# Edges of layers 0 and 1: load order, row shifts, a weight split and output banks

## What was changed

In layer 0: VectorE shifts and scales all of the last eight rows (gamma, beta), where it took every other of them; the loads for mamba are issued behind the load of the last row of x instead of three slots earlier; the low parts of the output weights are computed by GpSimd, not VectorE; ScalarE issues its three loads and the function table behind its first splits, and takes the query's bias ahead of the split of the output weights; in the last batch it normalises three rows, squares one, and normalises the fourth. In layer 1, the last odd rows of the projection go to the query's bank.

```diff
 def by_vector(i):
-    return i > DRAIN and (i - DRAIN) % 2 == 1
+    return i >= DRAIN
...
 # scalar_program, layer 0: ahead of, then behind the first four splits
-e.dma_start(bo[:], ...); e.dma_start(gamma[:], ...); e.dma_start(beta[:], ...)
-e.preload_act_table_set("natural_log_exp_and_others")
 for k in range(KT):
     split_x(k)
     e.activation(wq[0][:, k, :], raw["wq"][:, k, :], ACT.Copy, scale=HD0 ** -0.5)...
+e.dma_start(bo[:], ...); e.dma_start(gamma[:], ...); e.dma_start(beta[:], ...)
+e.preload_act_table_set("natural_log_exp_and_others")
...
-if t < KT: wait wo_loaded[t]; wo[0] = Copy(raw wo)      # ahead of qt
 if t < SLOTS: ... qt = Identity(ps[QUERY], bias=bq)
+if t < KT: wait wo_loaded[t]; wo[0] = Copy(raw wo)      # behind qt
-if 0 <= t - NORM < SLOTS:
+if 0 <= t - NORM < SLOTS - TQ:
     normalise(t - NORM)
+if t - NORM == SLOTS - TQ:
+    for q in range(TQ - 1):
+        normalise(SLOTS - TQ + q)
 if DRAIN <= t - SQUARE < SLOTS:
     square(t - SQUARE)
+if t - NORM == SLOTS - TQ:
+    normalise(SLOTS - 1)
...
 # vector_program, layer 0
-    if t < KT:
-        split_weight("wo", t, wo, wo_high, wo_low, 1.0)
...
 # gpsimd_program, layer 0, behind split_x(KT + t)
+    if t < KT:
+        w.wait_ge(wo_high, t)
+        e.tensor_tensor(wo[1][:, t, :], raw["wo"][:, t, :], wo[0][:, t, :].bitcast(F32), ALU.subtract).then_inc(wo_low.sem, 1)
...
 # sync_program, layer 0
-    if t == SLOTS:
+    if 0 <= t - PROJECT + 3 < SLOTS:
+        ... load the row t - PROJECT + 3 of x
+    if t == SLOTS + PROJECT - 4:
         ... load rinv, y, unit matrices, Win
-    if 0 <= t - PROJECT + 3 < SLOTS:
-        ... load the row t - PROJECT + 3 of x
...
 # layer 1
+def out_bank(i):
+    return QU if i > SLOTS - 8 and i % 2 else OU
 def project(i):
-    w.wait_ge(out_ready, i - 1)
+    w.wait_ge(out_ready, i - 1 if out_bank(i - 1) == out_bank(i) else i - 2)
+    if out_bank(i) == QU:
+        w.wait_ge(q_ready, SLOTS - 1)
     for k in range(KT):
-        done = mm3(e, ps[:, OU, :], ...)
+        done = mm3(e, ps[:, out_bank(i), :], ...)
```

More of the change, by code:

```diff
@@ L360, in by_vector @@
         def by_vector(i):
-            return i > DRAIN and (i - DRAIN) % 2 == 1
+            return i >= DRAIN
         def shifted_at(i):
             if by_vector(i):
-                return late_shifted, (i - DRAIN) // 2
-            return shifted, sum(not by_vector(j) for j in range(i))
+                return late_shifted, i - DRAIN
+            return shifted, i
         def out_bank(i):
@@ L433, in scalar_program @@
             w = Waiter(e)
-            e.dma_start(bo[:], spread(a["bo0"])).then_inc(bo_loaded.sem, 16)
-            e.dma_start(gamma[:], spread(a["gamma0"])).then_inc(gamma_loaded.sem, 16)
-            e.dma_start(beta[:], spread(a["beta0"])).then_inc(beta_loaded.sem, 16)
-            e.preload_act_table_set("natural_log_exp_and_others")
             def split_x(i):
@@ L475, in scalar_program @@
                 e.activation(wq[0][:, k, :], raw["wq"][:, k, :], ACT.Copy, scale=HD0 ** -0.5).then_inc(wq_high.sem, 1)
+            e.dma_start(bo[:], spread(a["bo0"])).then_inc(bo_loaded.sem, 16)
+            e.dma_start(gamma[:], spread(a["gamma0"])).then_inc(gamma_loaded.sem, 16)
+            e.dma_start(beta[:], spread(a["beta0"])).then_inc(beta_loaded.sem, 16)
+            e.preload_act_table_set("natural_log_exp_and_others")
             for t in range(END):
@@ L483, in scalar_program @@
                     split_x(KT + t)
-                if t < KT:
-                    w.wait_ge(wo_loaded[t])
-                    e.activation(wo[0][:, t, :], raw["wo"][:, t, :], ACT.Copy, scale=1.0).then_inc(wo_high.sem, 1)
                 if t < SLOTS:
@@ L491, in scalar_program @@
                     e.activation(qt[:, t % QR, :], ps[:, QUERY, :], ACT.Identity, bias=bq[:, t % KT:t % KT + 1]).then_inc(q_ready.sem, 1)
-                if 0 <= t - NORM < SLOTS:
+                if t < KT:
+                    w.wait_ge(wo_loaded[t])
+                    e.activation(wo[0][:, t, :], raw["wo"][:, t, :], ACT.Copy, scale=1.0).then_inc(wo_high.sem, 1)
+                if 0 <= t - NORM < SLOTS - TQ:
                     normalise(t - NORM)
+                if t - NORM == SLOTS - TQ:
+                    for q in range(TQ - 1):
+                        normalise(SLOTS - TQ + q)
                 if DRAIN <= t - SQUARE < SLOTS:
                     square(t - SQUARE)
+                if t - NORM == SLOTS - TQ:
+                    normalise(SLOTS - 1)
                 if 0 <= t - ROOT < SLOTS and (t - ROOT) % TQ == TQ - 1:
@@ L516, in vector_program, with split_weight @@
             w = Waiter(e)
[L518 to L521, removed]
+            def split_weight(k):
+                w.wait_ge(wq_high, k)
+                e.scalar_tensor_tensor(out=wq[1][:, k, :], in0=raw["wq"][:, k, :], scalar=HD0 ** -0.5, in1=wq[0][:, k, :].bitcast(F32),
+                                       op0=ALU.mult, op1=ALU.subtract).then_inc(wq_low.sem, 1)
             def mask_factor(b):
@@ L552, in vector_program @@
             for k in range(KT):
-                split_weight("wq", k, wq, wq_high, wq_low, HD0 ** -0.5)
+                split_weight(k)
             w.wait_ge(bq_loaded)
@@ L582, in vector_program @@
                     e.tensor_tensor(y[:, i % YR, :], y[:, i % YR, :], gamma[:], ALU.mult).then_inc(late_scaled.sem, 1)
-                    w.wait_ge(late_scaled, (i - DRAIN) // 2)
+                    w.wait_ge(late_scaled, i - DRAIN)
                     e.tensor_tensor(y[:, i % YR, :], y[:, i % YR, :], beta[:], ALU.add).then_inc(late_shifted.sem, 1)
@@ L630, in gpsimd_program @@
                     e.tensor_tensor(y[:, i % YR, :], y[:, i % YR, :], gamma[:], ALU.mult).then_inc(scaled.sem, 1)
-                    w.wait_ge(scaled, shifted_at(i)[1])
+                    w.wait_ge(scaled, i)
                     e.tensor_tensor(y[:, i % YR, :], y[:, i % YR, :], beta[:], ALU.add).then_inc(shifted.sem, 1)
@@ L695, in sync_program @@
                         e.dma_start(place, a[name].rearrange("(n a) -> n a", a=1)).then_inc(constants_loaded.sem, 16)
-                if t == SLOTS:
+                if 0 <= t - PROJECT + 3 < SLOTS:
+                    i = t - PROJECT + 3
+                    b, q = divmod(i, TQ)
+                    w.wait_ge(summed, i - XR)
+                    e.dma_start(xb[:, i % XR, :], a["x"][b, q * P:(q + 1) * P, :]).then_inc(x_loaded[i % XR].sem, 16)
+                if t == SLOTS + PROJECT - 4:
                     w.wait_ge(q_summed, last(rows - 1))
@@ L1529, in project @@
                 w.wait_ge(c_low, last(b))
-                w.wait_ge(out_ready, i - 1)
+                w.wait_ge(out_ready, i - 1 if out_bank(i - 1) == out_bank(i) else i - 2)
+                if out_bank(i) == QU:
+                    w.wait_ge(q_ready, SLOTS - 1)
                 for k in range(KT):
-                    done = mm3(e, ps[:, OU, :], [c_[:, b % 2, k, q * P:(q + 1) * P] for c_ in cs], [w_[:, k, :] for w_ in wo], k == 0, k == KT - 1)
+                    done = mm3(e, ps[:, out_bank(i), :], [c_[:, b % 2, k, q * P:(q + 1) * P] for c_ in cs], [w_[:, k, :] for w_ in wo], k == 0, k == KT - 1)
                 done.then_inc(projected.sem, 1)
@@ L1654, in vector_program @@
                     w.wait_ge(stored[i % LR], i // LR - 1)
-                    e.tensor_tensor(ot[:, i % LR, :], ps[:, OU, :], rest[:, i % LR, :], ALU.add).then_inc(out_ready.sem, 1)
+                    e.tensor_tensor(ot[:, i % LR, :], ps[:, out_bank(i), :], rest[:, i % LR, :], ALU.add).then_inc(out_ready.sem, 1)
                 if 0 <= t - SCORE < SLOTS:
```

## The computation

```python
# layer 0: q, k, v from x and ctx; 16 heads of 32
scores = ALPHA * (scores * mask) + (1.0 - ALPHA) * scores
scores = jnp.clip(scores, -SCORES_CLAMP, SCORES_CLAMP)
attn = jax.nn.softmax(scores, axis=-1)
context = jnp.einsum('bhqk,bhkd->bhqd', attn, v)
...
out = context @ Wo + bo
resid = query + out
x = (resid - mu) * jax.lax.rsqrt(var + LN_EPS) * gamma + beta
# layer 1
h = _mamba2_block(x, ...)          # starts with _rms(x, norm_w) @ in_proj_w
return _cross_attention(h, ...)    # ends with resid + ctx @ Wo
```

## The kernel as it stood

| what | value |
| --- | --- |
| median of 3 runs | 3135.29 us (3134.2 to 3138.45) |
| the profiled execution | 3135.84 us, its span 3134.0 us |
| PE busy | 2979.7 us, 95% |
| DVE, POOL, ACT busy | 2239.1, 1716.2, 1505.4 us |
| PE busy in 80 to 160 us | 60.76 of 80 us, granted clock 0.91 |
| PE busy in 720 to 760 us | 11.19 of 40 us, granted clock 0.63 |
| PE busy in 3100 to 3134 us | 26.87 of 34 us, granted clock 0.99 |

### Its profile

The page is one execution under the profiler, slowest core; times in us unless marked ns, Lnnn a source line. Parts: engine busy times, 40 slices in busy tenths (PEclk is TensorE's granted clock), DMA queues, the critical chain, the costliest instruction groups (busy, mean ns, idle before and its releaser), DMA issues. The chain is left out here.

```text
span 3134.0 us, 48863 instructions
## 1 busy us (share of the span) xinstructions
PE 2979.7 (95%) x17936; PEld 2234.1 (71%) x17936; DVE 2239.1 (71%) x3549; ACT 1505.4 (48%) x3252; POOL 1716.2 (55%) x1597
## 2 busy tenths in 40 slices
PE   8799999994999999999999999999999689999998
PEld 7645555553777887788778877887787567777775
DVE  3288989985877777777777777777777666666543
ACT  2357767765343333333333343334333377666663
POOL 0148899984766676676667666766676311111110
PEclk9999999997999999999999999999999799999999
DMA  5322333332322332223222322232222543444423
GB/s 192 113 70 93 104 107 105 107 110 93 117 88 72 92 117 77 82 91 114 77 86 91 106 86 85 92 106 77 91 94 92 170 133 126 143 148 151 162 69 100
DMA packets 198941, 331.48 MB, mean 106 GB/s; under 512 B 50592, under 2 KB 87072, under 8 KB 198192
## 3 DMA queue, kind: packets, MB, share of 16 engines
q1 hardware_dynamic: 198272, 327.58, 32.6%
q10 hardware_dynamic: 432, 0.79, 0.1%
HBM read 249.98 MB, written 78.32 MB: 105 GB/s over the span
## 5 line engine op out<-in xcount | busy, mean ns | idle before, releaser
L94 PE MATMUL mb_ps<-mb_yh,mb_wih 128*128 128x512 f32 (+1 forms) x1216 | 494.8, 407 | 16.8 <-DVE mb_cv L1159 7.5
L95 PE MATMUL mb_ps<-mb_yl,mb_wih 128*128 128x512 f32 (+1 forms) x1216 | 483.0, 397 | 0.0
L96 PE MATMUL mb_ps<-mb_yh,mb_wil 128*128 128x512 f32 (+1 forms) x1216 | 482.0, 396 | 0.0
L1317 POOL TENSOR_TENSOR mb_xw<-mb_xp,shared 128x192 f32<-128x192 f32 x256 | 214.6, 855 | 352.4 <-DVE shared L1197 251.7
L1159 DVE SCALAR_TENSOR_TENSOR mb_cv<-mb_ps,shared,mb_cv 128x511 f32<-128x511 f32 (+2 forms) x480 | 355.8, 741 | 57.0 <-ACT mb_cv L1029 44.9
L1724 POOL TENSOR_TENSOR l_sc<-l_sc,l_rs 128x616 f32<-128x616 f32 x64 | 77.9, 1217 | 515.6 <-DVE l_rs L1702 515.6
L1324 POOL TENSOR_TENSOR shared<-shared,mb_g 128x512 f32<-128x512 f32 x256 | 324.7, 1289 | 0.0
L1197 DVE TENSOR_TENSOR_SCAN shared<-shared,first_eyes 128x512 f32<-128x512 f32 x256 | 317.0, 1274 | 0.2 <-DMA shared<-scratch_decay 0.2
L1330 POOL TENSOR_TENSOR shared<-mb_ct,shared 128x384 f32<-128x384 f32 x256 | 296.3, 1177 | 0.0
L94 PEld LDWEIGHTS mb_ps<-mb_yh,mb_wih 128*128 128x128 f32 (+1 forms) x1216 | 224.0, 184 | 85.9 <-DVE mb_cv L1159 14.5
L1309 POOL TENSOR_TENSOR shared<-shared 128x512 f32<-128x512 f32 x128 | 164.9, 1288 | 214.5 <-DVE shared L1168 214.5
(11 more groups left out here) (238 smaller groups left out, 7388.8 us busy)
## 6 DMA issues: line engine op xcount, KB each, us to landing
shared<-scratch_decay SPq DMA_DIRECT2D x128, 512.0 KB, 5.3
shared<-scratch_prefix SPq DMA_DIRECT2D x128, 384.0 KB, 4.1
first_x<-in_xT SPq DMA_DIRECT2D x64, 256.0 KB, 2.7
l_xb<-in_x SPq DMA_DIRECT2D x64, 256.0 KB, 3.2
scratch_y<-l_y SPq DMA_DIRECT2D x64, 256.0 KB, 3.5
first_y<-scratch_y SPq DMA_DIRECT2D x64, 256.0 KB, 4.6
scratch_o<-first_y SPq DMA_DIRECT2D x64, 256.0 KB, 4.7
early_o_in<-scratch_o SPq DMA_DIRECT2D x64, 256.0 KB, 5.8
```

The lines of the kernel that those rows point to most:

```text
L94: e.matmul(out, w[0], x[0], start=start, stop=False)
L95: e.matmul(out, w[0], x[1], start=False, stop=False)
L96: return e.matmul(out, w[1], x[0], start=False, stop=stop)
L1317: e.tensor_tensor(xw[:, :, cols], xp[:, i % 2, 0:TQ - 1, cols], gm[:, i % GR, j, P - 1:LATE:P].unsqueeze(2).broadcast_to([P, TQ - 1, 64]), ...
```

## Forecast, written ahead of the run

The prediction took TensorE (95% busy) to bound the kernel nearly throughout, with only gaps at the edges of layers 0 and 1 to win: 8 + 0.5 + 4.2, about 13 us, giving 3122.5 us, range 3115 to 3129.

## Measured

The kernel needs nearly the same time, 0.44% less.

The changed kernel takes 3123.2 us, the median of five runs (3120.49 to 3123.94); the kernel before took 3135.29 us beside it. The ratio is 0.9956, with a 95% interval of 0.9943 to 0.9970: about 12 us faster. The profiled execution took 3120.49 us, with a span of 3118.5 us against 3134.0, so the two traces differ by 15.5 us, more than the medians; the executions that were traced lie at the fast end after and slightly above the median before.

The account below looks back on a forecast made before the run.

Parts of the forecast that it names:

- the start of layer 0: Start of layer 0: with the low parts on GpSimd, the second weighting matmul comes at about 153 us, 8 us earlier.
- The end of layer 0: End of layer 0: GpSimd's stall goes, but row 55's store waits behind the moved load; about 0.5 us gained.
- the end of layer 1: End of layer 1: five last rows each lose a late start of about 0.85 us behind the one bank's emptying; 4.2 us.
- the gain stays: Layer 0 behind the second weighting matmul: TensorE is full there, so the start's 8 us should stay.
- its earlier start gives little more: Start of layer 0: ScalarE's first split 2.8 us earlier gives little more, as x's next part still has to land.
- The way to the other side: End of layer 0: moved load at half speed, last four rows wait, about 17 us lost; time 3142 us; slower: chance 0.03.

## Afterwards

### Why the prediction was right, and where its terms were off

The forecast was 3122.5 us and the measured time 3123.2; the parts came out at other sizes than forecast, and in the traces they sum to 15.5 us, not to 13: 6.9 at the start of layer 0 (8 forecast), 2.2 at its end (0.5), 5.3 at the end of layer 1 (4.2), and 1.1 in mamba and at the start of layer 1, which no term held. That the sum came within 0.7 us is in part luck: errors of both signs met, and the changed kernel's median was 3123.2 us in one set of runs and 3125.38 in another.

The main cause of the gain in the traces is the start of layer 0, 6.9 of 15.5 us: the low parts of the output weights moved from VectorE to GpSimd. The second is the output banks of layer 1, with 5.3. The times don't rank the two: the kernel before with the split alone was 4.75 us faster (ratio 0.9969 to 0.9992), with the banks alone 5.6 us (0.9971 to 0.9989). On VectorE each of these four operations stood ahead of the mask multiply of a slot (one of layer 0's 64 tiles) and waited for ScalarE, which delayed the division of an earlier slot and with it TensorE's second weighting matmul (attention weights times values). With the changed kernel's split on GpSimd but ScalarE's old order, in an execution whose fifth tile of x, the first of the second batch, came at 135.78 us (135.86 in the trace of before), that matmul came at 153.94 us against 161.26, and VectorE's division of slot 3, the fourth tile, at 177.62 against 186.77: 9.1 us. The forecast had put that matmul at about 153 us, 8 us earlier. In the full change it came at 155.63, and the last division of layer 0 at 701.79 against 708.71, 6.9 us. The forecast that the gain stays held here: from slot 10 to slot 63, the last, VectorE's divisions take 462.5 us before and after, and from slot 3 to slot 10 59.4. It needn't hold in every execution: with the split alone, the trace lost its 2.7 us again between slots 3 and 10 (62.6 us), at a granted clock of 0.72 in 184 to 196 us against 1.00 before. The kernel with the banks alone, whose layer 0 is that of before, took 62.6 us there too, so the split isn't the cause.

What took some of this back in the traces is ScalarE's new order, of which the forecast had said that its earlier start gives little more, since the next part of x still has to land. It gives less than nothing there: all four traces with it show 3.73 to 4.53 us of idle time before the first scores, which then take 2.00 us; with the old order and a tile landed on time it was 1.95 and 2.14 us, and the scores took 1.10. In the one trace with the old order and the split on GpSimd, slot 3's division is 1.7 to 3.7 us earlier than in the four with the new order. The step that failed is the statement that the earlier start gives little: it counted the wait for the tile and left out the clock. In 136 to 142 us the granted clock was 0.50 in the changed kernel, that is 1.2 GHz, and 1.00, 2.4 GHz, with the old order. The Trainium skill says, in "TensorE: Matmul & The Clock Gate", section "What's actually happening", that the gate is set by how busy the array has been recently; these two traces agree, with 0.50 after 3.90 us idle and 1.00 after 1.95. The first mask multiply came at 138.65 us, against 138.80 with the old order, but the second, which waits for TensorE's work in that window, at 145.17 against 143.63. The ratios don't resolve the difference: 3121.77 us with the old order, 3125.38 us for the changed kernel beside it, with ratios of 0.9952 (0.9935 to 0.9968) and 0.9962 (0.9948 to 0.9977). So the size rests on traces, and on a single one with the old order.

The end of layer 0 was forecast as a stall moved, not removed, worth 0.5 us; it gave 2.2 in the traces. The mechanism held. The load of mamba's weights, issued at 709.42 us, stood ahead of the store of y's row 55, and the normalisation of row 59 waited 6.11 us for that, until 726.09: 16.7 us from the issue, where 17 had been forecast. The last store of rinv followed 13.8 us later, where 14 had been forecast. The Trainium skill says, in "DMA: Bandwidth & Descriptors", section "Queues, rings and completion order", that a DMA engine consumes the descriptors of a ring in ring order; the trace agrees, as a store of 256 KB behind a load of 4640 KB was seen landed only when that load, at 16.0 us, was through. Two runs size the two parts. With the loads at their old place and all else changed, layer 0 took 35.0 us from the last division to the last store of rinv, against 38.1: the new place costs 3.1 us. With the last shifts in turn on VectorE and GpSimd it took 41.3 us: having VectorE alone do them gains 3.2. Both sizes are good to about 1 us, as traces with the same end of layer 0 differ by up to that. So the shifts carry the gain there, and the moved load by itself loses. ScalarE's order in the last batch (three normalised, one squared, the fourth normalised) was not tried by itself. The forecast was 1.7 us short, from small terms: with the 6.9 us of the start added back, the load was issued at 716.3 us, not 717, the wait was 0.3 us and the rest 0.2 us shorter, together 1.2 us; the forecast had also rounded its own difference of 749.00 and 748 down to 0.5.

The end of layer 1 was forecast at 4.2 us, 0.85 for each of five rows, and gave 5.3. The five rows take 14.0 us instead of 19.28, in the change and with the banks alone, and the kernel with the banks alone was 5.6 us faster. The term was mis-sized: the forecast added the idle time shown before a row's first matmul, 0.78 us, and a little for the refill; the step from row to row, 3.86 us against 2.80, was there to be read and gives 1.05 us.

The way to the other side that the forecast named, a load at half its speed, didn't occur: it landed in 16.0 us (16.2 before). Its price was added up wrongly: 17 us lost at the end of layer 0 less the 4.2 of layer 1 end at 3148 us with nothing won at the start, and the 3142 given for it need a start that wins about 6.

### What to carry to other kernels

An operation off the bottleneck engine can cost the bottleneck its time if it stands in program order ahead of one that TensorE needs and itself waits for a third engine; move it to an engine that idles there. Before a start is moved forward, look at what ends the next wait: if that is a transfer that doesn't move too, the gain turns into idle time and, as in the four traces here, may go with a lower clock. A large load behind the last input isn't out of the way: it stands ahead of every store behind it in the same queue, and somebody may wait for one of them, here for 6.11 us.

### What the runs showed of the hardware that was not expected

ScalarE's loads were moved behind eight splits in its program, but were issued at the same time. In the changed kernel:

```profile
123.94 0.63 ACT L439 ACTIVATE l_xh<-first_x 128x512 fp32r<-128x512 f32 x1 [3.61 <-PEq L65]
124.16 0.38 ACTq L472 DMA_DIRECT2D l_bo<-in_bo  x1
...
127.59 0.62 ACT L471 ACTIVATE l_wqh<-first_wq 128x512 fp32r<-128x512 f32 x1
128.23 1.28 ACT L475 ACT_TABLE_LOAD   x1
```

In this trace the first load was issued at 124.16 us (124.15 before), while the last of the splits ahead of it in program order ran at 127.59: the engine's queue ran ahead of its arithmetic.

The start differs from execution to execution by more than a steady stretch does: with unchanged code the fifth tile of x landed at 135.86 and at 138.13 us, and by the last division the two traces were 5.9 us apart (708.71 and 714.62). Slot 3's division was 2.6 us apart, and another 3.1 us were lost between slots 3 and 10, where the later trace had a granted clock of 0.72 in 190 to 202 us and the earlier one 1.00; ahead of that, in 184 to 190 us, TensorE was busy for 3.51 of 6 us in the later and 4.84 in the earlier. Why the landing differs was not tried.
